# A small write behind every gather, and register tables that start at a multiple of 256 bytes

## The chip, the cores and the metric

The program runs on one core of one Trainium2 chip. The time is the device time of one execution in microseconds (us), median of several runs. Five engines work side by side, each with a queue of its own: TensorE (PE, with its weight loads as PEld), VectorE (DVE), ScalarE (ACT), GpSimd (POOL) and SyncE (SP, which here issues DMAs only).

## What is computed

One layer for a graph of 6250 nodes with 256 features and 100,000 edges, given as src and dst, with dst sorted in rising order:

```python
xn = layernorm(x)
neigh = segment_sum(xn[src], dst) / max(deg, 1)          # gnn: mean of the neighbours
gnn = l2norm(relu(concat([xn, neigh]) @ W + b))
x = x + gnn + mix(xn)                                    # mix: linear attention, 4 heads
x = x + ffn(layernorm(x))                                # ffn: 8 experts of 1024, best 2 of each node
```

## The kernel before

The nodes stand in 49 tiles of 128. The edges stand in 784 rows of 128, four rows to a quad, so there are 196 quads. The program has three stages.

**Start** (0 to about 89 us). Every tile of x is normalized and multiplied by the half of W that the neighbours meet; the product z goes to DRAM (z_d). Beside that the edge tables are built: srcT holds the source node of each edge, and rows_i, one row in SBUF (line 237), holds four tables for registers, 256 values each: place_at (where a turn adds), base_at (slot of the ring), need_at (how many quads must have landed) and free_at (how many turns must be done until a slot of the ring is free).

**Walk** (about 89 to 1300 us). GpSimd gathers rows of z: for each row of edges an indirect DMA (line 685) fetches 128 rows of z by 128 indices into a ring of 8 quads. Before the four gathers of quad q it waits until a slot of the ring is free (semaphore p_ready, against a register that line 678 loads for eight quads at a time), then until quad q-2 has landed, and its sequencer then raises quads_in (line 674, helper landed). PE takes the quads in 244 turns: a turn adds one quad to one tile of nodes, and where a quad reaches over two tiles, both have a turn with it. Turn j (line 1761) waits for quads_in, for the 0/1 matrix S of that turn that DVE builds (line 1280), and for a free PSUM bank; DVE then adds the result to the accumulator (line 1295). PE and DVE load the registers of eight turns at a time (lines 1749, 1753 and 1288). The order of the work between the turns is written out by hand: in turns 0 to 95 two turns go with each tile of pass A (keys and values, lines 1777 and 877); turns 96 to 107 go with the context of the attention (lines 1795 and 1802); from turn 108 on two or three turns go with each tile of pass B (lines 1825 to 1840 on PE, 1381 to 1410 on DVE), in which the attention is finished, and weights of the experts are loaded, split and folded in passing. The gathers are all of GpSimd's work in the walk.

**Rest** (about 1300 us to the end). The router ranks the nodes, GpSimd scatters them into buckets by expert (line 699, with plain copies of line 441 in between), and PE runs 56 tiles of 256 nodes through the experts (lines 1946 to 1971); GpSimd adds their results to the output (line 727). At the very start of the program GpSimd writes nine small tables with iota (helper iota_f, line 612).

The buffers of a stage are cut from one big SBUF tensor by lend, one after the other, in the order of the lines; tiny cuts single columns from another one. mv1 (130 columns) is the value matrix of the memory slots, used once between passes A and B. The lines that the change touches are 233 to 243 (mv1, rows_f), 277 (tiny columns), and 671 to 689 (the gathers).

Of the kernel before, what the change touches and what calls it, by code (L numbers as in the profile page):

```python
# [45 lines left out]
HID = HEADS * HD  # L46
MEM = 4
# [32 lines left out]
def until(eng, sem, value):  # L80

    if isinstance(value, int) and value <= 0:
        return
    eng.wait_ge(sem, value)
# [22 lines left out]
def build_program(nc, x, src, dst, gnn_W, gnn_b, w_qkv, mem_kv, w_out, b_out, g_out, g_pre,  # L107
                  Wr, br, ln_g, ln_b, W1, b1, W2, b2, out):
    ctx = ExitStack()
    with ctx:  # L110
# [9 lines left out]
        def sem(name):  # L120
            return ctx.enter_context(nc.semaphore(name))
# [22 lines left out]
        def lend(stage, n):  # L144

            at = taken[stage]
            taken[stage] += n
            assert taken[stage] <= EXPERTS * HC * D
            return (w1s if stage == "t" else w2s)[:, at:at + n]
# [71 lines left out]
        def tiny(n):  # L221
            used[0] += n
            assert used[0] <= 200
            return small[:, used[0] - n:used[0]]
# [8 lines left out]
        b2s = lend("b", D)  # L233
        w_qu = lend("b", DC * (HID + D)).rearrange("p (c n) -> p c n", c=DC)
        bg_bc, bo_bc, go_bc, M2, sB = (lend("b", D) for _ in range(5))
        mv1 = lend("b", HID + 2)[0:MEM]
        rows_f = lend("b", 4 * 2 * P)[0:1, :]
        rows_i = rows_f.bitcast(I32)
        place_at, base_at, need_at, free_at = (2 * P * k for k in range(4))
# [1 line left out]
        sqj = lend("b", D)  # L241
        bsplit = lend("b", D // 2).bitcast(BF16)
        bacc = lend("b", HIDDEN)

        def ub(v):
            n = RT * D
            return [v[:, k * n:(k + 1) * n].rearrange("p (t w) -> p t w", w=D) for k in range(2)]
# [27 lines left out]
        w2l = [S_r[:, :, :, :].rearrange("p a b n -> p (a b n)"), edge_tabs_r[:, 0:HC * D // 2]]  # L275

        pcol = tiny(1)
        pm = tiny(1)
        gpre = tiny(DC)
        svals = tiny(2)  # L280
# [43 lines left out]
        def tiny3(*shape):  # L324
# [27 lines left out]
            var_ready ln_sd ln_ready xn_ready xnT_mm xnT_ready z_mm z_ready z_copied  # L352
            sd_ready rstd_ready sel_ready qu_weights
            cmp_ready counts_ready srcf_ready qcol_ready cols_ready steps_in dstf_ready stepT_ready tables_ready
            quads_in s_built p_ready acc_done waits_passed
            xa_norm xaT_mm xa_ready xa_out kv_mm kv_act kv_dve kmaxT km_ready kmaxrowT kmaxrow_ready mk_exp ek_sub ek_exp ctx_mm
            ctx_ready ctxT_mm ctxT_ready M2_mm M2_ready
            xb_in sb_in s_made qu_mm qu_evac q_sub q_exp q_ready qT_mm qT_sb o_mm o_evac o_nrm bu_ready bu_out u_out
# [5 lines left out]
        s = {n: sem(n) for n in names}  # L364
# [69 lines left out]
        def z_stored(eng):  # L434
            for k in range(LN_BUFS):
                eng.wait_ge(z_out[k], 16 * (Z_POOL // LN_BUFS))
                eng.wait_ge(z_sent[k], 16 * ((LN_UNITS - 1 - Z_POOL - k) // LN_BUFS + 1))
# [172 lines left out]
        def _(pool):  # L610
            def iota_f(ap, pattern, base, mult):
                return pool.iota(ap, pattern=pattern, base=base, channel_multiplier=mult, allow_small_or_imprecise_dtypes=True)
# [11 lines left out]
            row = EJ * P  # L624
            last = (EP - 1) * row
            rows, rest = (EDGES - last) // P, (EDGES - last) % P
# [41 lines left out]
            pool.wait_ge(s["tables_ready"], 3)  # L668
            z_stored(pool)

            def landed(q):

                pool.wait_ge(g_in[q % IN_FLIGHT], 16 * QUAD * (q // IN_FLIGHT + 1))
                pool.sem_inc(s["quads_in"], 1)  # L674
            for q in range(QUADS):
                if q >= RING:
                    if q % REGS == 0:
                        _, frees = nc.values_load_multi_w_load_instructions(
                            rows_i[0:1, free_at + q:free_at + q + REGS], engines=[mybir.EngineType.Pool], min_val=1, max_val=TURNS)
                    pool.wait_ge(s["p_ready"], frees[q % REGS])  # L680
                if q >= IN_FLIGHT:
                    landed(q - IN_FLIGHT)
                for k in range(QUAD):
                    row = QUAD * q + k
                    pool.indirect_dma_start(out=ring_rows[:, row % (RING * QUAD), 0:D], out_offset=None, in_=z_d[:, :],  # L685
                                            in_offset=bass.IndirectOffsetOnAxis(ap=srcT[:, row:row + 1], axis=0)
                                            ).then_inc(g_in[q % IN_FLIGHT], 16)
            for q in range(QUADS - IN_FLIGHT, QUADS):
                landed(q)

# [346 lines left out]
        def _(dve):  # L1037
# [247 lines left out]
            def turn(j):  # L1285

                if j % REGS == 0:
                    _, loaded = nc.values_load_multi_w_load_instructions(
                        rows_i[0:1, place_at + j:place_at + j + REGS], engines=[mybir.EngineType.DVE], min_val=0, max_val=NT * PAYW,
                        skip_runtime_bounds_check_because="a count of at most NT tiles, times the width of one")  # L1290
                    places.update({j + k: v for k, v in enumerate(loaded)})
                dve.wait_ge(s["p_ready"], j + 1)
                until(dve, s["acc_done"], j)
                to = acc_flat[:, ds(places[j], ACCW)]
                dve.tensor_tensor(to, to, bank[j % DEPTH][:, 0:ACCW], ALU.add).then_inc(s["acc_done"], 1)  # L1295
                if j + DEPTH < TURNS:
                    build_S(j + DEPTH)
# [357 lines left out]
        def _(pe):  # L1655
# [90 lines left out]
            def turn(j):  # L1746

                if j % REGS == 0:
                    _, loaded = nc.values_load_multi_w_load_instructions(
                        rows_i[0:1, base_at + j:base_at + j + REGS], engines=[mybir.EngineType.PE], min_val=0, max_val=(RING - 1) * QW_RING,  # L1750
                        skip_runtime_bounds_check_because="a slot of the ring, times the width of one")
                    bases.update({j + k: v for k, v in enumerate(loaded)})
                    _, loaded = nc.values_load_multi_w_load_instructions(
                        rows_i[0:1, need_at + j:need_at + j + REGS], engines=[mybir.EngineType.PE], min_val=1, max_val=QUADS)
                    needs.update({j + k: v for k, v in enumerate(loaded)})
                pe.wait_ge(s["quads_in"], needs[j])
                pe.wait_ge(s["s_built"], j + 1)
                until(pe, s["acc_done"], j + 1 - DEPTH)
                for k in range(QUAD):
                    rows = ring[:, k * ACCW:(RING - 1) * QW_RING + (k + 1) * ACCW]  # L1760
                    m = pe.matmul(bank[j % DEPTH][:, 0:ACCW], S_of[j % DEPTH][:, k, :], rows[:, ds(bases[j], ACCW)],  # L1761
                                  start=(k == 0), stop=(k == QUAD - 1))
                m.then_inc(s["p_ready"], 1)
                follow()
# [270 lines left out]
```

## Time and profile before

| | |
|---|---|
| median of 3 runs | 2190.55 us (2188.79 to 2191.08) |
| the profiled execution | 2188.09 us |
| its span, first to last instruction | 2186.3 us |
| mean granted TensorE clock | 0.87 |

The rows that follow below come from one profiled execution, the one in the second line of the table. Busy time is the time in which an engine carries out instructions of its own; register loads, waits and DMA issues of a sequencer are not counted in it. "issue" as the cause of idle time means that the profile shows nothing the engine waited for. A "q" behind an engine's name is its sequencer.

### The profile page before, as it was taken

How to read it: one execution, taken by the hardware profiler on the slowest of the kernel's cores; microseconds unless marked ns; L12 is line 12 of the kernel's file. 1: busy time of each engine (PE TensorE's matmuls, PEld its weight loads, DVE VectorE, ACT ScalarE, POOL GpSimd, SP SyncE). 2: the span in 40 equal slices, each digit the busy share in tenths (PEclk: the TensorE clock that was granted, in tenths of full speed). 3: DMA queues.
4: the chain of work that ended last, by engine and by line, in shares of the span. 5: the costliest groups of instructions: out<-in, count | busy, mean ns of one | idle time of the engine just before them, and what ended most of it. 6: DMA issues, size and time to landing. Idle time of an engine off the chain costs nothing. (4 is left out here: it accounts for less than half of the span.)

```text
span 2186.3 us, 35331 instructions
## 1 busy us (share of the span) xinstructions
PE 1660.7 (76%) x9622; PEld 1389.5 (64%) x9623; DVE 1097.2 (50%) x3020; ACT 899.6 (41%) x1840; POOL 1136.9 (52%) x1150
## 2 busy tenths in 40 slices
PE   6766666776676767776767554567999999999997
PEld 5544555555554544444544443547999999999997
DVE  6522222222343545545555447844666666666663
ACT  6511111111123332313333336824666666666663
POOL 3277777777777764546565303771333333333333
PEclk9888888888898988988887885568999999999998
DMA  8344443443346664545465516973555555555554
GB/s 210 118 127 118 114 120 114 119 119 113 107 148 201 205 184 138 167 127 176 152 201 165 149 55 214 300 233 97 132 131 129 132 128 133 129 134 129 137 129 88
DMA packets 189256, 318.35 MB, mean 146 GB/s; under 512 B 33468, under 2 KB 134316, under 8 KB 188104
## 3 DMA queue, kind: packets, MB, share of 16 engines
q0 software_dynamic: 78432, 202.04, 35.0%
q1 hardware_dynamic: 101904, 112.55, 16.5%
q10 hardware_dynamic: 8824, 2.61, 0.5%
q8 instruction: 44, 0.72, 0.1%
q14 instruction: 52, 0.43, 0.1%
HBM read 237.61 MB, written 80.26 MB: 145 GB/s over the span
## 5 line engine op out<-in xcount | busy, mean ns | idle before, releaser
L685 POOL DMA_INDIRECT w2s_lent<-z_d,edge_tabs_lent x784 | 770.1, 982 | 422.4 <-issue 249.3
L1295 DVE TENSOR_TENSOR acc_lent<-acc_lent,bank 128x258 f32 x244 | 103.0, 422 | 683.5 <-PE bank L1761 673.4
L1761 PE MATMUL bank<-w2s_lent,S_lent 128*128 x976 | 307.1, 470 | 155.2 <-issue 104.0
L1761 PEld LDWEIGHTS bank<-w2s_lent,S_lent 128*128 128x128 f32 x976 | 221.5, 237 | 229.5 <-issue 187.2
L1761 PE MATMUL bank<-w2s_lent,G 128*128 x976 | 277.8, 435 | 73.4 <-POOLq L674 73.2
L1761 PEld LDWEIGHTS bank<-w2s_lent,G 128*128 128x128 f32 x976 | 202.5, 216 | 137.1 <-issue 98.2
L727 POOL DMA_INDIRECT out_dram<-G,acc_lent x112 | 178.5, 1593 | 199.8 <-DVE G L1623 126.5
L1019 ACT ACTIVATE G<-bank,acc_lent 128x256 f32<-128x256 f32 x448 | 187.9, 470 | 195.9 <-PE bank L1948 109.4
L1969 PE MATMUL bank<-w2s,acc 128*128 x896 | 262.3, 293 | 1.9 <-DMA edge_tabs<-w2lo_d 1.9
L1946 PE MATMUL bank<-acc 128*128 128x256 f32 x896 | 257.8, 288 | 3.2 <-DVE acc L1610 3.2
L1602 DVE TENSOR_TENSOR acc<-w1s,acc 128x512 fp32r<-128x512 f32 x224 | 155.1, 693 | 204.5 <-ACT acc L1006 185.2
L1947 PE MATMUL bank<-acc 128*128 128x256 f32 x896 | 253.3, 283 | 0.0
L1948 PE MATMUL bank<-acc 128*128 128x256 f32 x896 | 253.3, 283 | 0.0
L1971 PE MATMUL bank<-w2s,acc 128*128 x896 | 252.2, 281 | 0.0
L877 ACT ACTIVATE w1s<-bank,r 128x256 f32<-128x256 f32 x49 | 23.2, 474 | 396.1 <-PE bank L1777 396.1
L904 ACT ACTIVATE w2s_lent<-w2s_lent 128x128 f32<-128x128 f32 x49 | 15.2, 310 | 409.4 <-DVE w2s_lent L1383 409.4
L1946 PEld LDWEIGHTS bank<-acc 128*128 128x128 f32 x896 | 170.5, 190 | 3.8 <-issue 3.8
L1969 PEld LDWEIGHTS bank<-w2s,acc 128*128 128x128 f32 x896 | 170.5, 190 | 2.1 <-issue 2.1
L1948 PEld LDWEIGHTS bank<-acc 128*128 128x128 f32 x896 | 170.9, 191 | 0.0
L1947 PEld LDWEIGHTS bank<-acc 128*128 128x128 f32 x896 | 170.8, 191 | 0.0
L1971 PEld LDWEIGHTS bank<-w2s,acc 128*128 128x128 f32 x896 | 169.0, 189 | 0.0
L1643 DVE TENSOR_TENSOR acc<-G,acc 128x512 fp32r<-128x512 f32 x224 | 154.2, 689 | 7.5 <-ACT acc L1029 7.3
(314 smaller groups left out, 3051.7 us busy)
## 6 DMA issues: line engine op xcount, KB each, us to landing
S<-w2lo_d POOLq DMA_DIRECT2D x56, 512.0 KB, 3.9
edge_tabs<-w2lo_d POOLq DMA_DIRECT2D x56, 512.0 KB
acc_lent<-bucket_d SPq DMA_DIRECT2D x56, 266.0 KB, 2.9
w2s_lent<-z_d,edge_tabs_lent POOLq DMA_INDIRECT x784, 2.8
bu_d<-w2s_lent SPq DMA_DIRECT2D x98, 128.0 KB
w2s_lent<-bu_d SPq DMA_DIRECT2D x12, 768.0 KB, 9.2
w1s<-in_L_ffn_W_dram SPq DMA_DIRECT2D x8, 1024.0 KB, 5.8
w2s_lent<-in_L_ffn_W_dram SPq DMA_DIRECT2D x32, 256.0 KB, 5.1
```

Of the source, the lines that this page charges most:

```text
L685: pool.indirect_dma_start(out=ring_rows[:, row % (RING * QUAD), 0:D], out_offset=None, in_=z_d[:, :], in_offset=bass.IndirectOffsetOnAxis( ...
L727: pool.indirect_dma_start(out=out[:, :], out_offset=bass.IndirectOffsetOnAxis(ap=nid[par][:, j:j + 1], axis=0), in_=ys[par][:, j, :], in_o ...
L1019: g = act.activation(raw[q % 2][:, k * MT:(k + 1) * MT], bank[q][:, k * MT:(k + 1) * MT], ACT.Gelu, bias=b1c[1 - par][:, 2 * q + k:2 * q + ...
L1295: dve.tensor_tensor(to, to, bank[j % DEPTH][:, 0:ACCW], ALU.add).then_inc(s["acc_done"], 1)
L1602: dve.tensor_tensor(w1lo[:, :, cols].bitcast(F32R), w1_part(e, q), w1hi[:, :, cols], ALU.subtract).then_inc(s["w1_ready"], 1)
L1643: dve.tensor_tensor(hlo[:, cols].bitcast(F32R), raw[q % 2], hhi[:, cols], ALU.subtract).then_inc(s["h_split"], 1)
L1761: m = pe.matmul(bank[j % DEPTH][:, 0:ACCW], S_of[j % DEPTH][:, k, :], rows[:, ds(bases[j], ACCW)], start=(k == 0), stop=(k == QUAD - 1))
L1946: pe.matmul(to, hi, x_hi, start=(k == 0), stop=False)
L1947: pe.matmul(to, hi, x_lo, start=False, stop=False)
L1948: m = pe.matmul(to, lo, x_hi, start=False, stop=(k == DC - 1))
L1969: pe.matmul(to[j], hi, w_hi, start=False, stop=False, skip_group_check=True)
L1971: m = pe.matmul(to[j], lo, w_hi, start=False, stop=(c == HC - 1), skip_group_check=True)
```

## The change

Behind each of the 784 gathers GpSimd writes a constant 0 with an iota into 8 columns of a spare tile, idle, in all 128 partitions; four such places take turns. The iota behind gather n waits until the one four before it is done. Apart from that wait nothing reads idle or waits for the new semaphore, rested. The buffer mv1 moves behind bacc, so that rows_f, and with it the four tables for registers, begins 130 columns (520 bytes) earlier.

```diff
         bg_bc, bo_bc, go_bc, M2, sB = (lend("b", D) for _ in range(5))
-        mv1 = lend("b", HID + 2)[0:MEM]
         rows_f = lend("b", 4 * 2 * P)[0:1, :]
...
         bacc = lend("b", HIDDEN)
+        mv1 = lend("b", HID + 2)[0:MEM]
...
         pcol = tiny(1)
+        idle = tiny(32).rearrange("p (k n) -> p k n", n=8)
...
-            quads_in s_built p_ready acc_done waits_passed
+            quads_in rested s_built p_ready acc_done waits_passed
...
+            def rest(n):
+
+                until(pool, s["rested"], n - 3)
+                iota_f(idle[:, n % 4, :], [[0, 8]], 0, 0).then_inc(s["rested"], 1)
+
             def landed(q):
...
                     pool.indirect_dma_start(out=ring_rows[:, row % (RING * QUAD), 0:D], out_offset=None, in_=z_d[:, :],
                                             in_offset=bass.IndirectOffsetOnAxis(ap=srcT[:, row:row + 1], axis=0)
                                             ).then_inc(g_in[q % IN_FLIGHT], 16)
+                    rest(row)
```

## Rows read from the trace of the kernel before

**Rows 1.** The page, part 1: busy time, share of the span, instructions.
```profile
PE 1660.7 (76%) x9622; PEld 1389.5 (64%) x9623; DVE 1097.2 (50%) x3020; ACT 899.6 (41%) x1840; POOL 1136.9 (52%) x1150
```

**Rows 2.** Busy time of each engine by stretch; columns in its first line.
```profile
core 0: us, PE busy (x) PEld busy (x) DVE busy (x) ACT busy (x) POOL busy (x), PEclk, DMA share, GB/s
89.00:541.00 452.00, 305.39 (x1142) 228.26 (x1143) 115.51 (x253) 58.88 (x143) 339.02 (x351) 0.83 0.41 118
541.00:1253.00 712.00, 488.96 (x1771) 335.35 (x1770) 340.99 (x910) 211.94 (x378) 431.07 (x434) 0.85 0.53 163
```

**Rows 3.** Waits of PE, 89 to 541 us: us in total, times, longest.
```profile
PE bank L1761 <- POOLq L674: 114.2, 55, 6.0
```

**Rows 4.** Line 685, the gathers, 89 to 541 us: ns min/median/max; idle before them.
```profile
L685 POOL DMA_INDIRECT w2s_lent<-z_d,edge_tabs_lent x351: 942/946/1437, 89.6 to 540.8; - x176
...
  PE bank L1761: 1.5, 5
...
DMA to landing us min/median/max: 2.7/2.8/4.2
```

**Rows 5.** Timeline of GpSimd, second and third gather: start us, us, what, [idle <-releaser].
```profile
91.25 0.95 POOL L685 DMA_INDIRECT w2s_lent<-z_d,edge_tabs_lent  x1 [0.30 <-issue]
92.50 0.95 POOL L685 DMA_INDIRECT w2s_lent<-z_d,edge_tabs_lent  x1 [0.30 <-issue]
```

**Rows 6.** Timelines of GpSimd and PE, 537 to 593 us: gathers, ends of two waits.
```profile
537.05 0.95 POOL L685 DMA_INDIRECT w2s_lent<-z_d,edge_tabs_lent  x1 [0.30 <-issue]
...
540.51 0.79 PE L1761 MATMUL bank<-w2s_lent,G 128*128 x1 [3.22 <-POOLq L674]
...
592.74 0.79 PE L1761 MATMUL bank<-w2s_lent,S_lent 128*128 x1 [4.51 <-POOLq L674]
```

**Rows 7.** Timeline of GpSimd, 784 to 787 us.
```profile
784.62 1.17 POOL L685 DMA_INDIRECT w2s_lent<-z_d,edge_tabs_lent  x1 [3.28 <-PE bank L1761]
```

**Rows 8.** Waits of PE, 541 to 1300 us.
```profile
PE bank L1761 <- issue: 73.5, 15, 6.6
...
PE bank L1761 <- POOLq L674: 7.7, 2, 4.5
```

**Rows 9.** Timeline of GpSimd, start of the program, rows merged where alike.
```profile
0.41 0.10 POOL L2025 MEMSET const-float32-0.0<- 128x1 f32 x1 [0.27 <-issue]
...
0.50 0.12 POOL L2025 MEMSET const-uint8-127<- 128x1 uint8 x1
...
1.55 0.53 POOL L612 IOTA small<- 128x2 f32 x5
```

**Rows 10.** Groups by line and shape, GpSimd, 0 to 3 us: busy us, mean ns.
```profile
L612 POOL IOTA small<- 128x8 f32 x3 | 0.3, 142 | 0.0
...
L612 POOL IOTA small<- 128x49 f32 x1 | 0.2, 180 | 0.0
```

**Rows 11.** Timeline of GpSimd, 1378 to 1463 us: an indirect copy, two behind plain ones.
```profile
1378.90 0.96 POOL L699 DMA_INDIRECT bucket_d<-acc_lent,edge_tabs_lent  x1 [0.30 <-issue]
...
1380.76 1.04 POOL L699 DMA_INDIRECT bucket_d<-acc_lent,edge_tabs_lent  x1 [0.30 <-issue]
...
1461.33 1.22 POOL L699 DMA_INDIRECT bucket_d<-acc_lent,edge_tabs_lent  x1 [0.30 <-issue]
```

**Rows 12.** Line 674, GpSimd's sequencer, 89 to 541 us: ns min/median/max.
```profile
L674 POOLq EVENT_SEMAPHORE  x87: 17/3013/4385, 96.5 to 540.3; - x87
```

**Rows 13.** Register loads: line 678 whole, line 678 at 369 us, line 642.
```profile
L678 POOLq TENSOR_LOAD <-w2s_lent x24: 1824/1832/3311, 123.4 to 1203.7; - x24
...
L678 POOLq TENSOR_LOAD <-w2s_lent x1: 1917/1917/1917, 369.3 to 369.3; - x1
...
L642 POOLq TENSOR_LOAD <-S_lent x1: 612/612/612, 41.1 to 41.1; - x1
```

**Rows 14.** Timeline of GpSimd: the gather behind the first of the stops.
```profile
235.69 0.94 POOL L685 DMA_INDIRECT w2s_lent<-z_d,edge_tabs_lent  x1 [2.31 <-issue]
```

## What I predict, and why

> **What bounds the kernel now.** I began with the page's busy shares: no engine is full over the whole span, and GpSimd (POOL) with 52% looks harmless [rows 1]. That is an average over three stages, so the next view is the busy time by stretch. In 89 to 541 us PE is busy for 305 of 452 us and GpSimd for 339, and DVE and ACT for far less; from 541 to 1253 PE has 489 of 712 and GpSimd 431 [rows 2]; after that the gathers are over. Neither engine is full in the first stretch, so I asked who waits for whom there: PE's long wait is for the count of landed quads (line 674), 114.2 us in 55 waits [rows 3]. GpSimd, on the other hand, waits for nobody: of the 351 gathers begun in that stretch the median lasts 946 ns, and its waits for PE come to 1.5 us, each the ordinary 0.30 us [rows 4]. The timeline shows the beat: a gather starts every 1.25 us, 0.95 marked busy and 0.30 ahead of each mark [rows 5]. So **the stretch 89 to 541 is paced by GpSimd, one gather after the other, though the page calls it three quarters busy**.
>
> Then I looked for the place where this ends. PE's wait that ends at 540.51 is the last but one of its waits for a quad [rows 6]; the last, 4.51 us at 592.74, stands at turn 104, one of the turns ahead of which PE loads registers [rows 6]. From 784.62 on GpSimd stops for PE instead, because the ring of 8 quads is full [rows 7]; from 541 to 1300 PE's turns wait 73.5 us in 15 stops for nothing that is shown ("issue": its own register loads), and 7.7 us for quads, the two waits just named [rows 8]. So a microsecond per gather counts up to 540.51 and not after. The gather which released that wait is the 348th: the 351st begins at 540.8, the 348th three beats earlier at 537.05, and a gather takes a median 2.8 us to land [rows 4, 6].
>
> **The change part by part.** *One: the iotas.* 784 iotas of 128x8 are added, each behind a gather in GpSimd's own queue; 347 of them lie ahead of the 348th gather, on the path. GpSimd never stands idle there for another engine, so no wait hides them: the only cover is whatever of the 0.30 us ahead of a gather is spare. The price of one has to come from the start of the program, where nine iotas run back to back. Five of them, beginning with the 128x2, fill 0.53 us, and the last (128x49) lasts 0.180; the four starts before it are thus (0.53 - 0.18) / 4 = 0.088 us apart [rows 9, 10]. The marked duration of a 128x8 iota is 0.142 [rows 10]. I take the spacing, because what counts is how long the next instruction is held up. 347 x 0.088 = **30.5 us**.
>
> The Trainium skill says the same of the choice (Perfetto Trace Analysis, GPSIMD Engine Instruction): take a GpSimd instruction's time from the spacing of starts and not from the reported span. By the spans the sum would be 347 x 0.142 = 49 us. The trace agrees with the rule: the spans of these five add up to more than the 0.53 us in which they ran.
>
> The bounds of this price: below, four memsets of one column that start from 0.41 to 0.50, 0.03 us apart [rows 9], 347 x 0.03 = 10 us. Above, the span of 0.142, 49 us, and on top of it what a gather may lose behind an instruction of another kind: four indirect copies that follow a plain one in the third stage, the shortest 0.98 and these two 1.04 and 1.22 us, last 1.07 in the mean where their neighbours last 0.96 [rows 11], 0.107 more, though these follow a DMA and write from the other side. Below nothing is a rival of its own (D).
>
> *Two: the new wait.* Iota n waits until iota n-4 is done, four gathers or 5 us earlier; it is always met. Queued behind it is the next gather, so if it weren't, the price would be a gather's. The iotas also pass through GpSimd's sequencer, which must report each landed quad in time. It stands 3.0 us in the median, of the 5.0 us that a quad takes, in that very wait for a landing [rows 12], and four more short instructions fit in there; cost nothing, and a few us if its queue were so short that the register loads (1.83 us and eight asserts, every eighth quad [rows 13]) came out of cover ten times.
>
> *Three: the gaps of 2.3 us.* Three times in the first 348 gathers, at every 112th, GpSimd stops for 2.0 to 2.3 us with nothing named; the first of the three is in [rows 14]. They come by the count of gathers, which doesn't change: nothing.
>
> *Four: the tables.* rows_f moves from column 13506 to 13376 of w2s (counted from the lend calls), 8 bytes past a multiple of 256 to a multiple of 256. A load of eight values (32 bytes) straddled one such boundary once in eight loads, for GpSimd ahead of quad 56: 1917 ns, where the median is 1832 and loads that straddle nothing reach 3311 [rows 13]. One value takes 612 [rows 13], so (1832 - 612) / 7 = 0.17 us per further value, and no fixed part is left to save. On GpSimd the load hides under the landing wait; on PE the 15 stops of [rows 8] are exposed. I take nothing; were an aligned PE load to take half of the 1.83 us, two loads per stop, 15 x 1.83 = 27 us would come back (rival E).
>
> *What is late next.* After turn 95 the loss stays as it is only if GpSimd still outruns PE. It fills the ring, 8 quads x 4 x 1.25 = 40 us of lead, within the 182 or so gathers from 541 to 784.62, which is 0.22 us of lead per gather. An iota of 0.088 leaves more than half of that. Above 0.22 PE would go on waiting. The stretch after 1253 does not change.
>
> **The sum.** The profiled execution took 2188.09 us (its span 2186.3 and 1.8 around it), 2.5 below the median 2190.55. 2188.1 + 30.5 = 2218.6; against the median 2221.1. I forecast **2221**.
>
> **The rivals.** *B, the gather pays too:* each gather behind an iota starts cold. 0.088 + 0.107 = 0.195 each, 347 x 0.195 = 68, so 2258. For it: the four copies of [rows 11], and that a gather behind a pause is marked with 1.17 instead of 0.95 [rows 7]. Against: that 1.17 is rather the 0.30 ahead of the mark moved into it. It decides wherever the gather's marked time rises.
>
> *C, the iota is free:* it fits into the 0.30 ahead of each gather, 2190. Against: the 0.30 also stands ahead of an indirect copy that follows a plain copy [rows 11], so it looks like the gather's own head, not a pause. The Trainium skill (GPSIMD Engine Reference, Instruction dispatch) says that each of the engine's cores takes the next instruction as soon as its share of the last is done, for a dispatch of tens of cycles. No row here shows single cores; by it the price would lie near the memsets' 10 us, in my range.
>
> *D, faster:* a gather that starts after a pause needs 1.17 us all told, the beat is 1.25 [rows 5, 7]; so 0.08 may be a handover that only stands between two gathers. If an iota of 0.03 breaks that up, the beat is 1.20, 347 x 0.05 = 17 us less, 2173. It decides from the point where the iota's own share is under 0.08 and the handover goes. Against: no row shows an indirect copy that starts sooner behind another kind.
>
> *E, the tables pay:* 2221 - 27 = 2194.
>
> **How the numbers follow.** Forecast (10 to 49 us more, 2200 to 2240) 0.47; B 0.18; C 0.18; E 0.05; D 0.12. The likeliest is the forecast, 2221. Range: down to C, 2189; up through B to 2260. That leaves out D and some 0.05 of B with the dearest iota (0.142 + 0.107), 0.17 together. Within 0.2%, 4.4 us, is about what a measurement of this kernel tells from no change: C and E, 0.23. Slower by more 0.65, faster by more 0.12.
>
> **What would show it.** Right: iotas between the gathers, a beat of about 1.34 us, gathers still at 0.95, the first gather near 90 us as now, PE's wait of turn 95 ending near 571, and all after it as long as now. The beat decides: 1.25 is C, 1.20 D, 1.45 B. A beat of 1.34 with an end under 2200 would say that my stretch is wrong, or the register loads became shorter; their medians tell which. GpSimd's waits for PE after 784 should shrink by the lead it loses. I am wrong altogether if GpSimd begins to wait for landings or for registers in front of gathers, or if the iotas bring configuration entries with them of their own.

## The result, and the profile after

| | before | after |
|---|---|---|
| median of 8 runs each | 2189.93 us | 2138.58 us (2125.25 to 2144.14) |
| ratio, 95% interval | | 0.9759 (0.9736 to 0.9781) |
| profiled execution; its span | 2188.09; 2186.3 us | 2136.91; 2135.1 us |
| mean granted TensorE clock | 0.87 | 0.885 |

The kernel became 51 us faster; the forecast was 31 us slower, in a range from 2189 to 2260. In after the gathers are line 691, the iota is line 613, the landing report is line 680, the turn of PE is line 1768, and the register loads are lines 684 (GpSimd), 1756 and 1760 (PE) and 1295 (DVE).

Busy times of after (page, part 1), to be held against [rows 1]:

```profile
PE 1641.1 (77%) x9622; PEld 1377.0 (64%) x9623; DVE 1097.3 (51%) x3020; ACT 899.1 (42%) x1840; POOL 1272.4 (60%) x1934
```

GpSimd has 784 instructions and 135.5 us more, as the change says. But PE is 19.6 us less busy with the same 9622 instructions. The iotas, which run on another engine, give no reason for that.

GpSimd's timeline of after, second and third gather (start us, us, what, idle before it):

```profile
92.66 0.96 POOL L691 DMA_INDIRECT w2s_lent<-z_d,edge_tabs_lent  x1 [0.16 <-issue]
93.62 0.16 POOL L613 IOTA small<- 128x8 f32 x1
93.94 0.95 POOL L691 DMA_INDIRECT w2s_lent<-z_d,edge_tabs_lent  x1 [0.16 <-issue]
```

The iota begins where the gather's mark ends and lasts 0.16; then 0.16 are idle. So 0.32 stand between two marks where [rows 5] have 0.30, and the beat is 1.27 to 1.28: the median over the first 347 went from 1.251 to 1.274. **An iota costs 0.023 us of the beat, not 0.088.** The 348th gather begins at 546.06, 9.0 us later than in [rows 6]; 1.4 of this stood already at the first gather (91.00 against 89.63), so 7.6 came between the two. Behind the 348th PE's wait of turn 95 ends at 549.86:

```profile
546.06 0.95 POOL L691 DMA_INDIRECT w2s_lent<-z_d,edge_tabs_lent  x1 [0.16 <-issue]
...
549.86 3.22 PE L1768 MATMUL bank<-w2s_lent,G 128*128 x8 [3.08 <-POOLq L680]
```

PE's waits of after, 89 to 541 us (us in total, times, longest), against [rows 3]:

```profile
PE bank L1768 <- POOLq L680: 144.4, 71, 5.4
```

Before, the 114.2 us for quads and the next row of the same view made 144.6:

```profile
PE bank L1761 <- issue: 30.4, 10, 4.1
```

The stops (waits put down to "issue") are gone from the list and the sum stays: in this stretch PE waits for GpSimd anyway, so what it saves elsewhere turns into waits for quads.

The register loads by line, in before (ns min/median/max, first and last start); GpSimd's stands in [rows 13]:

```profile
L1749 PEldq TENSOR_LOAD <-w2s_lent x31: 1931/1936/3555, 90.7 to 1278.6; - x31
...
L1753 PEldq TENSOR_LOAD <-w2s_lent x31: 1927/1935/3237, 92.7 to 1280.7; - x31
...
L1288 DVEq TENSOR_LOAD <-w2s_lent x31: 1841/2089/3660, 88.5 to 1284.9; - x31
```

And in after:

```profile
L684 POOLq TENSOR_LOAD <-w2s_lent x24: 568/577/1223, 127.1 to 1152.5; - x24
...
L1756 PEldq TENSOR_LOAD <-w2s_lent x31: 587/590/926, 92.1 to 1226.5; - x31
...
L1760 PEldq TENSOR_LOAD <-w2s_lent x31: 586/589/822, 92.8 to 1227.3; - x31
...
L1295 DVEq TENSOR_LOAD <-w2s_lent x31: 594/596/1627, 89.9 to 1233.0; - x31
```

**Every load of eight values fell from 1.8 to 2.1 us to 0.57 to 0.60 us**, in each of its 24 or 31 places: not one boundary in eight, but all of them. PE makes two in a row ahead of every eighth turn, so its stop lost 2 x 1.35 = 2.7 us. PE's waits of after from 541 to 1300 us, against [rows 8]:

```profile
PE bank L1768 <- issue: 27.4, 11, 3.7
...
PE bank L1768 <- POOLq L680: 14.0, 6, 6.4
```

The longest stop went from 6.6 to 3.7 us. What is left of it is some 1.2 us of loads and 2.3 us of eight register operations and asserts (line 1760: the last load begins at 1227.3 and lasts 0.59, the last assert follows at 1230.2).

The same work in both is what lies between turn 96, the first behind GpSimd's stretch, and the start of turn 243, the last. Busy time by stretch (columns as in [rows 2]) in before:

```profile
557.20:1298.80 741.60, 513.72 (x1851) 352.81 (x1852) 358.90 (x966) 227.82 (x408) 418.83 (x421) 0.86 0.51 157
...
1298.80:2186.30 887.50, 770.95 (x6268) 750.80 (x6266) 558.77 (x1529) 544.88 (x1140) 348.24 (x333) 0.89 0.58 148
```

And in after:

```profile
563.70:1247.90 684.20, 493.06 (x1851) 340.67 (x1852) 358.89 (x966) 227.46 (x408) 496.78 (x848) 0.89 0.55 170
...
1247.90:2135.10 887.20, 769.03 (x6268) 749.00 (x6266) 558.80 (x1529) 544.87 (x1140) 348.82 (x333) 0.90 0.58 148
```

So all of the gain lies here: 741.6 became 684.2, 57.4 us less, with the same 1851 matmuls. Turn 96 began 6.5 us later than before, and the rest of the program has the same length, 887.5 and 887.2: -57.4 + 6.5 - 0.3 = -51.2 us, the change of the span. Of the 57.4, PE's idle time gave 36.7 (227.9 to 191.1: the stops inside this stretch -43.7, waits for quads and other engines +7.0) and its busy time 20.7, at a granted clock that went from 0.86 to 0.89.

A single stop shows where the second part comes from. PE's timeline at turn 144 of before (start us, us, what, idle before it):

```profile
777.23 3.80 PE L1761 MATMUL bank<-w2s_lent,S_lent 128*128 x8 [5.13 <-issue]
```

And after:

```profile
767.34 2.01 PE L1768 MATMUL bank<-w2s_lent,S_lent 128*128 x8 [2.25 <-issue]
```

The eight matmuls of the turn last 3.80 us behind a stop of 5.13 and 2.01 behind one of 2.25. The stretches of these two turns (columns as in [rows 2], so the granted clock is the third number from the right) show what differs, before:

```profile
777.20:782.50 5.30, 5.27 (x13) 4.07 (x14) 1.30 (x4) 0.00 (x0) 3.23 (x4) 0.50 0.72 227
```

And after:

```profile
767.30:770.50 3.20, 3.16 (x15) 2.70 (x16) 1.02 (x3) 0.00 (x0) 2.87 (x5) 1.00 0.94 258
```

0.50 is the lower level (1.2 GHz), 1.00 the higher (2.4). Ahead of 19 turns from 96 on PE loads registers. Their eight matmuls lasted over 3 us in 12 of the 19 before and in 5 after, and took 61.3 and 47.2 us in all, which is 14.1 of the 20.7. So a long stop was dear twice: while PE stood, and while it ran at the lower clock behind it. That the stop brings the clock down is read from the two going together; no run changed one without the other.

### The profile page after: what moved, and what is told of

The parts are those of the page before. It is cut to its first block and busy times, and to the rows that moved or that the text cites. A ratio compares the mean times of both kernels' runs of the same rounds, so it can differ in the third digit from the quotient of the medians.

```text
span 2135.1 us, 36115 instructions
## 1 busy us (share of the span) xinstructions
PE 1641.1 (77%) x9622; PEld 1377.0 (64%) x9623; DVE 1097.3 (51%) x3020; ACT 899.1 (42%) x1840; POOL 1272.4 (60%) x1934
## 5 line engine op out<-in xcount | busy, mean ns | idle before, releaser
L691 POOL DMA_INDIRECT w2s_lent<-z_d,edge_tabs_lent x784 | 778.2, 993 | 227.4 <-issue 155.8
L1768 PE MATMUL bank<-w2s_lent,S_lent 128*128 x976 | 285.8, 445 | 99.4 <-POOLq L680 69.8
L1768 PEld LDWEIGHTS bank<-w2s_lent,S_lent 128*128 128x128 f32 x976 | 208.1, 222 | 168.2 <-issue 130.4
```

## The experiments

Two questions: which half of the change made the gain, and what makes a load dear. Times are medians; a ratio is against the kernel before on the same chip.

**One half alone.** The move of mv1 without iotas:

```diff
-        mv1 = lend("b", HID + 2)[0:MEM]
         rows_f = lend("b", 4 * 2 * P)[0:1, :]
...
         bacc = lend("b", HIDDEN)
+        mv1 = lend("b", HID + 2)[0:MEM]
```

> Only rows_f and mv1 change places, no iota. Loads theory (the shorter register loads bring the gain, the iotas cost 9 us): the eight-value loads take 0.58 to 0.60 us on GpSimd, PE and DVE, the beat of the gathers is 1.251 us, turn 95 starts near 541 us, and the time is 2138 - 9 = 2129 us. Iota theory (the iotas bring the gain and the loads are short because of them): loads at 1.83 to 1.94 us and 2190 us.

2130.71 us, ratio 0.972 (0.9678 to 0.9763), near the 2129 expected; loads 0.57 to 0.60 us; beat 1.251; the 348th gather at 536.4. Its busy time from turn 96 to turn 243 (columns as in [rows 2]) is close to that of after:

```profile
553.30:1237.90 684.60, 497.20 (x1851) 344.00 (x1852) 357.79 (x965) 227.25 (x408) 421.80 (x424) 0.89 0.56 170
```

The move alone makes the whole gain.

The iotas without the move (after, with mv1 back ahead of rows_f):

```diff
+        mv1 = lend("b", HID + 2)[0:MEM]
         rows_f = lend("b", 4 * 2 * P)[0:1, :]
...
         bacc = lend("b", HIDDEN)
-        mv1 = lend("b", HID + 2)[0:MEM]
```

> Only the iotas, rows_f stays where it was. Loads theory: loads at 1.83 to 1.94 us, beat 1.273 instead of 1.251, 347 x 0.022 = 8 us more at turn 95 and at the end, 2198 us. Iota theory: 2138 us. My recorded price of 0.088 per iota: beat 1.34 and 2221 us.

2194.55 us, ratio 1.0014 (0.9991 to 1.0038); loads 1.83 to 2.07 us; beat 1.277; the 348th gather at 546.9, 9.9 us later than before. The loads theory had put 2198. In the trace the iotas cost some 10 us up to the 348th gather. Over the whole program they can't be told from nothing: turns 96 to 243 took 731.9 us here where before took 741.6, though the loads are as long; why isn't settled.

**Is the iota's price a cover or a handover?** After, with a shorter instruction:

```diff
-                iota_f(idle[:, n % 4, :], [[0, 8]], 0, 0).then_inc(s["rested"], 1)
+                pool.memset(idle[:, n % 4, 0:1], 0.0).then_inc(s["rested"], 1)
```

> The changed kernel with a memset of one column in place of each iota (the tables as in the changed kernel). In the changed kernel the 0.30 us ahead of a gather became 0.16 of iota and 0.16 of idle time. Handover theory (half of the 0.30 stands only between two gathers, and any instruction replaces it with its own time): a memset of 0.10 gives 0.95 + 0.10 + 0.16 = 1.21 us per gather, 347 x 0.06 = 22 us under the changed kernel, 2117 us. Cover theory (the 0.30 runs from the end of a gather, and an instruction that fits in costs nothing): beat 1.25, 2130 us. If every instruction costs the same: beat 1.273, 2138 us.

2126.64 us, ratio 0.9706 (0.9656 to 0.9756). GpSimd's timeline of this kernel:

```profile
92.06 0.95 POOL L691 DMA_INDIRECT w2s_lent<-z_d,edge_tabs_lent  x1 [0.19 <-issue]
93.01 0.12 POOL L675 MEMSET small<- 128x1 f32 x1
93.31 0.94 POOL L691 DMA_INDIRECT w2s_lent<-z_d,edge_tabs_lent  x1 [0.19 <-issue]
```

0.12 busy and 0.19 idle are the old 0.30, the beat is 1.25 again (median 1.254), as the cover theory had it. So part of the 0.30 us ahead of a gather covers a short instruction. The shortest beat is 1.246, where in before it is 1.244: no handover is broken up, and rival D falls.

And with a second iota, which should find no cover left:

```diff
         pcol = tiny(1)
+        idle2 = tiny(32).rearrange("p (k n) -> p k n", n=8)
...
-                iota_f(idle[:, n % 4, :], [[0, 8]], 0, 0).then_inc(s["rested"], 1)
+                iota_f(idle[:, n % 4, :], [[0, 8]], 0, 0)
+                iota_f(idle2[:, n % 4, :], [[0, 8]], 0, 0).then_inc(s["rested"], 1)
```

> The changed kernel with two iotas behind each gather. If the first one only uses up a cover and the second pays its full spacing of 0.088: beat 1.36 us. If it pays its marked span: 1.44 us. If the cover takes two: 1.28. With 1.36 GpSimd stays the pace maker beyond turn 95, since PE is faster now: between 347 x 0.088 = 30 and 532 x 0.088 = 47 us more than the changed kernel, 2169 to 2185 us.

2181.21 us in one run, within the 2169 to 2185 expected for a second iota that pays in full. Its timeline:

```profile
92.78 0.96 POOL L693 DMA_INDIRECT w2s_lent<-z_d,edge_tabs_lent  x1 [0.15 <-issue]
93.74 0.24 POOL L614 IOTA small<- 128x8 f32 x2
94.14 0.95 POOL L693 DMA_INDIRECT w2s_lent<-z_d,edge_tabs_lent  x1 [0.15 <-issue]
```

Two iotas fill 0.24 us where one filled 0.16, and the median beat is 1.357, 0.083 more than in after: the second pays what I had taken for the first. It is the spacing of starts again and not the mark of 0.164. The rule cited from the Trainium skill (Perfetto Trace Analysis, GPSIMD Engine Instruction), to go by the spacing of starts and not by the reported duration, is borne out by both iotas. What failed was to take the spacing of iotas that run back to back and use it for one that stands between two gathers.

**Must it be 256?** The tables 16 bytes past a multiple of 256, no iotas:

```diff
-        mv1 = lend("b", HID + 2)[0:MEM]
+        lend("b", 4)
         rows_f = lend("b", 4 * 2 * P)[0:1, :]
...
         bacc = lend("b", HIDDEN)
+        mv1 = lend("b", HID + 2)[0:MEM]
```

> No iotas; rows_f begins 16 bytes past a multiple of 256, so each load of 32 bytes begins 16 past a multiple of 32. If a multiple of 16 is enough: loads near 0.6 us and about 2129 us. If it takes a multiple of 32 or more: loads at 1.83 us and about 2190 us.

2125.62 us in one run, and the loads are as short:

```profile
L679 POOLq TENSOR_LOAD <-w2s_lent x24: 569/574/720, 123.5 to 1138.5; - x24
...
L1750 PEldq TENSOR_LOAD <-w2s_lent x31: 587/592/824, 90.7 to 1212.6; - x31
```

A start at a multiple of 16 bytes is enough. The 256 of the change isn't what counts. Off such a multiple only starts 8 bytes past it were run, so other offsets are not shown.

**Whose loads?** No iotas and mv1 moved, with single tables shifted inside rows_f, which for that is 64 columns longer and filled by four copies in place of two. First only DVE's table (place_at) starts 8 bytes off:

```diff
-        mv1 = lend("b", HID + 2)[0:MEM]
-        rows_f = lend("b", 4 * 2 * P)[0:1, :]
+        rows_f = lend("b", 4 * 2 * P + 64)[0:1, :]
...
-        place_at, base_at, need_at, free_at = (2 * P * k for k in range(4))
+        place_at, base_at, need_at, free_at = table_at = (2, 2 * P + 4, 4 * P + 4, 6 * P + 4)
...
         bacc = lend("b", HIDDEN)
+        mv1 = lend("b", HID + 2)[0:MEM]
...
-                for b in range(2):
-                    a = dve.tensor_copy(rows_i[:, b * 4 * P:(b + 1) * 4 * P], bank[6 + b][0:1, 0:4 * P])
+                for k, at in enumerate(table_at):
+                    a = dve.tensor_copy(rows_i[:, at:at + 2 * P], bank[6 + k // 2][0:1, k % 2 * 2 * P:(k % 2 + 1) * 2 * P])
```

> No iotas. Only the table place_at, which DVE loads, begins 8 bytes past a multiple of 16; the other three are at multiples of 16. DVE's loads should take 2.1 us, PE's and GpSimd's 0.59. If PE's two loads ahead of every eighth turn carry the gain: 2131 us, at most 5 us more. If DVE's loads carry it: 19 loads after turn 95 x 1.5 us = 28 us more, 2159 us.

Then only PE's two (base_at and need_at); against before the rest of the edit is the same, and this line differs:

```diff
-        place_at, base_at, need_at, free_at = (2 * P * k for k in range(4))
+        place_at, base_at, need_at, free_at = table_at = (0, 2 * P + 2, 4 * P + 2, 6 * P + 4)
```

> No iotas. Only base_at and need_at, which PE loads, begin 8 bytes past a multiple of 16. PE's loads should take 1.94 us, DVE's and GpSimd's 0.59. If PE's loads carry the gain: 19 stops after turn 95 x 2 x 1.35 us = 51 us more, 2182 us. If DVE's loads do: 2131 us.

DVE's off: 2142.51 us, ratio 0.9777 (0.9728 to 0.9826), between the two times expected. PE's off: 2184.8 us, ratio 0.9971 (0.9944 to 0.9999), near the 2182 expected if PE's loads carry the gain. Loads of the second, by line:

```profile
L1749 PEldq TENSOR_LOAD <-w2s_lent x31: 1931/1935/3699, 91.7 to 1274.4; - x31
...
L1288 DVEq TENSOR_LOAD <-w2s_lent x31: 593/598/1434, 89.5 to 1280.8; - x31
```

Its busy time from turn 96 to turn 243 (columns as in [rows 2]):

```profile
560.20:1294.80 734.60, 513.17 (x1852) 352.56 (x1853) 359.07 (x966) 227.95 (x408) 420.53 (x421) 0.86 0.52 158
```

With PE's loads alone long again nearly all of the gain is gone; PE's busy time (513.2) and the clock (0.86) are those of before, and the turns behind stops are slow again (over 3 us in 15 of 19, where the move alone has 8). So it is PE's stops, and the clock went back with them. DVE's long loads cost 12 us by the medians (2142.51 against 2130.71), but the two intervals overlap, so what they are worth stays open.

**Is it the sum of the loads or the length of a stop?** Before, with registers of four turns at a time, still 8 bytes off:

```diff
-REGS = 8
+REGS = 4
```

> The kernel before with four registers per load in place of eight, rows_f 8 bytes past a multiple of 16 as there. If a load off the boundary pays per value (0.61 us for one, 0.17 for each further one): 1.13 us per load, and two stops of 2.3 us on PE for one of 3.9: 13 us more, 2203 us. If it pays a fixed amount: 1.83 us per load and 19 x 3.9 = 74 us more, 2264 us.

2154.66 us in one run; both expectations missed. The loads last 0.95 to 1.0 us, twice as many, so their sum per eight turns (4 x 1.0 against 2 x 1.94) is the same, and yet the kernel is 37 us faster than before's 2192.06 on that chip. One of its loads, by line:

```profile
L1749 PEldq TENSOR_LOAD <-w2s_lent x61: 997/1002/1599, 90.9 to 1241.7; - x61
```

PE's stops, 541 to 1300 us:

```profile
PE bank L1761 <- issue: 35.0, 15, 3.2
```

The longest stop is half of before's (3.2 against 6.6), and the total too (35.0 against 73.5), though the loads' sum is the same. How that can be is seen at before's last stop. Its first load starts at 1278.6 (the last start in the row of line 1749 above); PE's timeline of before around it:

```profile
1281.23 1.91 PE L1761 MATMUL bank<-w2s_lent,G 128*128 x8
1282.97 0.22 PE L1743 MATMUL bank<-ones_b,before 128*128 128x128 bf16 x1
1285.29 2.01 PE L1761 MATMUL bank<-w2s_lent,S_lent 128*128 x8 [2.10 <-DVE G L1280]
```

And the asserts behind its loads, by line:

```profile
L1753 PEldq SEQ_ASSERT  x248: 18/18/18, 95.0 to 1285.0; - x124
```

The sequencer was taken up from 1278.6 to 1285.0, 6.4 us, but PE still had work queued up to 1283.19 and lost only the last 2.10 (put down to DVE's matrix in the timeline; the asserts end there as well). So a stop shows with what it lasts beyond the work queued ahead of it, and two stops of half the length would each have that cover; this reading rests on the one stop and the two totals. By it the price is not the sum of the loads but the uninterrupted length.

Both together, the moved tables and REGS = 4, no iotas:

```diff
-REGS = 8
+REGS = 4
...
-        mv1 = lend("b", HID + 2)[0:MEM]
         rows_f = lend("b", 4 * 2 * P)[0:1, :]
...
         bacc = lend("b", HIDDEN)
+        mv1 = lend("b", HID + 2)[0:MEM]
```

> The tables moved as in the change, no iotas, and registers loaded four at a time, so that every load reads 16 bytes that start at a multiple of 16 bytes. Theory of 16-byte reads (an aligned load takes one read of about 0.29 us per 16 bytes, as the single values of the third stage with 0.27 to 0.31): loads of 0.27 to 0.32 us on all three engines, PE's stop half as long as with aligned loads of eight, time at or below that kernel's 2131, 2115 to 2131, since 0.58 us per stop is at most 11 us over 19 stops and GpSimd's beat of 1.25 us is as before. Rival (an aligned load has a fixed price of about 0.57 us whatever its length): loads of 0.55 to 0.60 us, twice as many of them, time 2131 to 2145. Second rival (a price per value, as of the loads that start 8 bytes off, 0.07 us per value): 0.29 too, and then this run doesn't tell the two apart, but loads of 0.45 or more would speak against both.

2123.89 us, ratio 0.9704 (0.9633 to 0.9775), within the 2115 to 2131 of the first theory, with loads a little over its 0.27 to 0.32 us. One of its loads, and PE's waits from 541 to 1300 us:

```profile
L1749 PEldq TENSOR_LOAD <-w2s_lent x61: 328/332/556, 91.6 to 1214.8; - x61
```

Its waits:

```profile
PE bank L1761 <- POOLq L674: 16.1, 10, 5.4
PE bank L1761 <- issue: 13.5, 16, 1.8
```

Four aligned values take 0.33 us and eight 0.59: 0.26 more for the second 16 bytes, as one read of 0.25 or so per 16 bytes would have it, though the rows show durations and no reads. A price per value would not do: on GpSimd one value takes 0.294 (line 411) and four take 0.326. The stops shrank again, but from turn 96 to turn 243 it took 683.9 us, where the moved tables alone took 684.7: stops this short have no more to give here, and PE's waits for quads came to 16.1 us. This kernel, the one with the memset and the two with moved tables and no iotas lie from 2124 to 2131 us. Their medians lie under the 2138.58 of the change, but where there is an interval it overlaps with that of the change, so the runs don't show the iotas' few us in the whole time.

## Why the prediction was wrong

**The step that failed is "Four: the tables", taken at nothing.** The load of eight values was held to have no fixed part left to save. It rested on two rows of [rows 13] that I read wrongly. First, 612 ns for one value came from a single instance; 112 single loads on GpSimd in the third stage (line 411) have a median of 293 ns. Second, I asked only whether a load straddled a multiple of 256 bytes, found one in eight that did and no difference, and took that as the test of alignment. But the tables stood 8 bytes past a multiple of 16 as well, all eight loads alike, so no row of before could show the contrast. A comparison inside one trace can't price a property that all its rows share. The sum itself didn't say "no fixed part" either: 612 - 174 leaves 0.44 us. With 293 ns for one value only 0.07 is fixed, and each further value costs (1832 - 293) / 7 = 0.22 us; in after, with 577 for eight, it is 0.04 in the mean. So what could be saved lay in the further values, whose price the step took as given. What was at stake was in sight: 1832 ns for eight values against about 0.3 us for one.

**Rival E had the place right and the price too small.** It named the 15 exposed stops of [rows 8]. It took half of a load's time where 70% went: (1.936 - 0.59) x 2 x 15 = 40 us; the stops of [rows 8] fell by 46.1 us. The 20.7 us less of PE's busy time, at the higher clock, stood in no step. E had a chance of 0.05, beside a step that took nothing on the misread rows.

**"One: the iotas" was mis-sized.** 30.5 us were forecast; the wait of turn 95 ends at 549.86 where [rows 6] have 540.51, 9.3 us, with the 1.4 us by which the first gather came later in it. The spacing of 0.088 is right for iotas back to back (0.083 for the second one), but the first finds cover in the 0.30 us ahead of a gather: 0.12 of marked time costs 0.003, 0.16 costs 0.023. I had argued against C that the 0.30 is the gather's own head, since it also stands behind plain copies; the memset shows that part of it isn't. The 9 us lie just under the lower bound of 10 us that the memsets had given, close to C.

**B and D fell**: the gather's mark stayed at 0.95 (median 952 ns against 946), and no beat of after was under 1.27.

**What held, and how far.** GpSimd paces PE up to turn 95: the total of PE's waits there stayed at 144 us although its stops went. That it does so nowhere after held for before, where one wait for quads follows (4.5 us at turn 104); once PE was faster, four did (9.9 us at turns 120 to 127). The wait on rested is never seen to hold a gather up; the sequencer's wait for a landing shrank from [rows 12]'s median of 3013 to 1622 ns and still covered the rest. The stretch after the walk kept its length. The text also named the sign to look for, an end under 2200 with shorter register loads, and that is what came.

PE's faster walk eats into GpSimd's lead: its waits for PE from 541 to 1300 us fell from 142.6 to 56.2 us. With the tables alone they are 71.7, so most of it comes from PE and the smaller part from the iotas. GpSimd's wait for PE in before:

```profile
POOL w2s_lent L685 <- PE bank L1761: 142.6, 31, 12.9
```

And in after:

```profile
POOL w2s_lent L691 <- PE bank L1768: 56.2, 20, 7.8
```

## What to carry to other kernels

Put tables from which sequencers load registers at a multiple of 16 bytes, and let each load start at one: here that is 0.59 instead of 1.94 us for eight values. Judge a sequencer's stop by its uninterrupted length against the work still queued on its engine, and look at the granted clock of the turn behind it too. When a change seems to do one thing and moves buffers as well, price the move by what the moved data is used for, and ask of each "no difference" whether the rows compared differ in the property at all.

## What was not expected of the hardware

- A register load costs by its start: eight values 0.57 to 0.60 us at a multiple of 16 bytes and 1.83 to 2.09 us 8 bytes off; four values 0.33 and 0.95 to 1.0. Off the multiple that is 0.23 to 0.26 us per value on the three engines, aligned 0.07 to 0.09. The Trainium skill (Runtime: NRT & Kernel Launch, Instruction fetch mechanics) gives about 200 ns per register for the loads that the runtime puts in; the kernel's own loads 8 bytes off lie somewhat above that, the aligned ones far below.
- Behind a long stop TensorE's granted clock stood at its lower level: eight matmuls took 3.80 us at 0.50 behind 5.13 us idle and 2.01 at 1.00 behind 2.25.
- A GpSimd instruction of 0.12 us between two gathers added 0.003 us to the beat, one of 0.16 added 0.023, and a second of its kind 0.083.
